# A first batch taken in token halves, with the fills of its weights shared out anew, products of zeros in two idle stretches, a reordered queue and an own buffer for the last result

## The edit

The load of the first x is two DMAs of two token tiles each, and the moments, the inverse deviation, the normalization, the transposes and the splits of batch 0 go by these halves. The hi and lo weights of k, q and g become one tensor each; VectorE fills the rows of ones of k and q in one memset, ScalarE the zeros of all lo weights and of g's hi weight, and a small DMA the row of v, in place of seven memsets and a copy on VectorE. The large load of constants moves from ScalarE's queue to the end of SyncE's. Both centrings of q get banks of their own and come ahead of the first k projection. TensorE gets eight products of zeros at the start and fourteen behind the last transposes of the attention output. The last batch's result goes to a buffer of its own, and the store of the one before is issued by ScalarE. The queues of all engines are reordered: the second half of g's projections of a batch, with what goes with it, opens the next `body`, and within `body` and `final` products, roundings and gates swap places. The diff is cut; the rest of it is such swaps, the wiring of semaphores, and the row of constants.

```diff
         sbank = bank[7]
-        wbank = (dbank, sbank)
...
         def _(sp):
-            sp.dma_start(x_in[:, :, :], x_v[0]).then_inc(ld_x, 16)
+            for h in range(2):
+                sp.dma_start(x_in[:, tiles(h), :], x_v[0][:, tiles(h), :]).then_inc((half0["ld"], ld_x)[h], 16)
...
+            sp.dma_start(cst[:, 2 * P:], consts[0:P, :]).then_inc(ld_cst, 16)
...
             for h in range(2):
...
-                sp.dma_start(out_v[B - 1][:, tiles(h), :], y_out[:, tiles(h), :]).then_inc(st_out, 16)
+                sp.dma_start(out_v[B - 1][:, tiles(h), :], last_y[:, tiles(h), :]).then_inc(st_out, 16)
             sp.wait_ge(st_out, 16 * (B + 1))
...
-                i = "kqgv".index(n)
-                dst, src = wbank[half], w_f[n][:, HALF * half:HALF * half + HALF]
+                dst, src = wbank[n][half], w_f[n][:, HALF * half:HALF * half + HALF]
                 pe.wait_ge(ld_ident, 16)
                 pe.wait_ge(ld_w[n], 16)
-                need(pe, w_lo_ready, i, 2, half - 1)
+                if n in "gv":
+                    pe.wait_ge(w_lo_ready, {"g": 1, "v": 5}[n] + half)
                 if n == "q":
                     for a in range(2):
...
+            def transpose_x0(h):
+                pe.wait_ge(ld_ident, 16)
+                for t in range(NT)[tiles(h)]:
+                    pe.wait_ge(xn_ready, t + 1)
+                    mm = pe.transpose(abank[h][:, P * t:P * t + P], xn[:, t, :], ident)
+                mm.then_inc((half0["tr"], xt_tr)[h], 1)
+            def warm(n, dst):
+                for _ in range(n):
+                    pe.matmul(dst[:, :], zt[:, 0, :, :].rearrange("p g w -> p (g w)"),
+                              zt[:, :, :, :].rearrange("p t g w -> p (t g w)"), start=True, stop=True)
+            def warm_start():
+                pe.wait_ge(zt_zero, 1)
+                warm(8, sbank)
+            def warm_end():
+                warm(14, last_k[1])
             def project_k(b, par, i):
                 t, half = i // 2, i % 2
                 first = isinstance(b, int) and b == 0
                 cols = slice(HALF * half, HALF * half + HALF)
-                if i == 0:
+                if first and i == 0:
+                    pe.wait_ge(half0["hi"], 1)
+                    pe.wait_ge(half0["lo"], 1)
+                elif i == (4 if first else 0):
                     need(pe, xthi_ready, b, 1, 1)
                     need(pe, xtlo_ready, b, 1, 1)
-                if first and i < 2:
+                if first and i < 4:
                     pe.wait_ge(w_lo_ready, i + 1)
...
             def first():
+                warm_start()
+                transpose_x0(0)
                 centre("k", 0)
-                transpose_x(0)
                 centre("k", 1)
+                transpose_x0(1)
+                centre("q", 0)
+                centre("q", 1)
                 project_k(0, 0, 0)
                 project_k(0, 0, 1)
                 project_k(0, 0, 2)
                 project_k(0, 0, 3)
-                centre("q", 0)
                 project_k(0, 0, 4)
                 project_k(0, 0, 5)
+                project_k(0, 0, 6)
+                centre("g", 0)
+                centre("g", 1)
+                project_k(0, 0, 7)
                 add_ktx(0, 0)
-                centre("q", 1)
-                project_k(0, 0, 6)
-                project_k(0, 0, 7)
                 add_ktx(0, 1)
                 add_ktx(0, 2)
-                centre("g", 0)
-                centre("g", 1)
                 project_q(0, 0, 0)
                 project_q(0, 0, 1)
                 add_ktx(0, 3)
+                add_ktx(0, 4)
+                project_q(0, 0, 2)
                 centre("v", 0)
-                project_q(0, 0, 2)
                 project_q(0, 0, 3)
                 centre("v", 1)
-                add_ktx(0, 4)
+                add_ktx(0, 5)
+                add_ktx(0, 6)
                 project_q(0, 0, 4)
                 project_q(0, 0, 5)
-                transpose_wm()
-                add_ktx(0, 5)
-                add_ktx(0, 6)
                 add_ktx(0, 7)
                 project_q(0, 0, 6)
                 project_q(0, 0, 7)
                 ktv(0, 0)
                 ktv(0, 1)
                 project_g(0, 0, 0)
+                transpose_wm()
+                denominators(0)
                 project_g(0, 0, 1)
-                denominators(0)
-                transpose_x(1)
                 project_g(0, 0, 2)
-                transpose_den(0)
                 project_g(0, 0, 3)
-                project_g(0, 0, 4)
-                project_g(0, 0, 5)
-                transpose_z(0)
-                project_g(0, 0, 6)
-                project_g(0, 0, 7)
             def body(b, par, two):
+                transpose_den(b - 1)
+                transpose_x(b)
+                project_g(b - 1, 1 - par, 4)
+                project_g(b - 1, 1 - par, 5)
+                transpose_z(b - 1)
+                project_g(b - 1, 1 - par, 6)
+                project_g(b - 1, 1 - par, 7)
...
+                project_out(B - 1, 2)
                 tail_r(B - 2)
-                numerators(B - 1, 3, abank, spare=2)
-                project_out(B - 1, 2)
+                project_out(B - 1, 3)
                 tail_v(B - 2)
-                project_out(B - 1, 3)
                 project_out(B - 1, 4)
+                project_out(B - 1, 5)
                 tail_mix(B - 2)
-                project_out(B - 1, 5)
                 project_out(B - 1, 6)
                 project_out(B - 1, 7)
                 end_attn(0)
                 end_attn(1)
+                warm_end()
                 end_x2(0)
                 end_x2(1)
+                end_r(0)
                 end_k(0)
                 end_k(1)
-                end_r(0)
                 end_r(1)
                 end_v(0)
+                end_mix(0)
                 end_v(1)
-                end_mix(0)
                 end_mix(1)
...
+            def zero_rows(dst, s):
+                act.activation(dst[C - DW:C, :, :], zero[C - DW:C, 0:1].rearrange("p (a n) -> p a n", a=1)
+                               .to_broadcast([DW, dst.shape[1], dst.shape[2]]), ACT.Copy).then_inc(s, 1)
+            def zero_lo():
+                zero_rows(kqg_lo[:, :, :], lo_rows)
+            def zero_g():
+                zero_rows(kqg_hi[:, 2:3, :], g_rows)
...
                     act.activation(wv_aug[0:C - 1, heads, 0:D], src.rearrange("p (h d) -> p h d", d=D),
                                    ACT.Copy).then_inc(wv_ready, 1)
                 else:
-                    act.wait_ge(fills, 1 + i)
+                    if n == "k":
+                        act.wait_ge(one_rows, 1)
+                    if n == "g":
+                        act.wait_ge(g_rows, 1)
...
+            def end_store():
+                act.wait_ge(y_ready, B - 1)
+                act.dma_start(out_v[B - 2], y_out[:, :, :]).then_inc(st_out, 16)
...
                 act.activation(r_t[:, tokens(h)], last_r[h][:, tokens(h)], ACT.Tanh, scale=0.5).then_inc(last["r"], 1)
             act.dma_start(cst[:, 0:2 * P], fill).then_inc(ld_ident, 16)
-            act.dma_start(cst[:, 2 * P:], consts).then_inc(ld_cst, 16)
+            act.dma_start(wv_aug[C - 1:C, :, :],
+                          consts[P:P + 1, 0:H * KVW].rearrange("a (h w) -> a h w", w=KVW)).then_inc(ld_rows, 16)
             def first():
+                zero_lo()
+                zero_g()
                 round_w("k", 0)
+                round_w("k", 1)
+                split_xt0(0)
+                split_xt0(1)
                 split_x(0)
-                split_xt(0, 0)
-                round_w("k", 1)
+                round_w("q", 0)
+                round_w("q", 1)
                 exp_k(0, 0)
-                round_k(0, 0)
                 exp_k(0, 1)
                 exp_k(0, 2)
+                round_k(0, 0)
                 exp_k(0, 3)
...
-            def fill_w(n, row):
-                dve.memset(w_hi[n][C - DW:C, :].bitcast(F32), row)
-                dve.memset(w_lo[n][C - DW:C, :].bitcast(F32), 0.0).then_inc(fills, 1)
-            def fill_wv():
-                dve.memset(wv_aug[C - DW:C, :, 0:D], 0.0)
-                dve.wait_ge(ld_ident, 16)
-                dve.tensor_copy(wv_aug[:, :, D:KVW], ident[:, C - 1:C].rearrange("p (h w) -> p h w", h=1)
-                                 .to_broadcast([P, H, KVW - D])).then_inc(wv_rows, 1)
+            def fill_rows():
+                dve.memset(kqg_hi[C - DW:C, 0:2, :].bitcast(F32), 1.0).then_inc(one_rows, 1)
             def rest_w(n, half):
                 i = "kqg".index(n)
                 cols = slice(HALF * half, HALF * half + HALF)
                 dve.wait_ge(w_hi_ready, 2 * i + half + 1)
-                dve.tensor_tensor(w_lo[n][0:C - 1, cols], wbank[half][0:C - 1, :],
+                dve.wait_ge(lo_rows, 1)
+                dve.tensor_tensor(w_lo[n][0:C - 1, cols], wbank[n][half][0:C - 1, :],
```

(251 more changed lines are left out.)

146 lines of the change are left out of this document (68 added, 78 removed).

## What the kernel has to compute

```python
q, k = elu(xn @ Wq) + 1, elu(xn @ Wk) + 1            # xn = _layernorm(x), 16 heads of 64
v, g = xn @ Wv, sigmoid(xn @ Wg + bg)
kv = einsum('bhnd,bhne->bhde', k, v);  k_sum = k.sum(axis=-2)
z = 1.0 / clip(einsum('bhnd,bhd->bhn', q, k_sum), 1e-06)
out = einsum('bhnd,bhde->bhne', q * SCALE, kv) * z[..., None] * g
x = x + _layernorm(merge_heads(out) @ Wo)
y = _layernorm(x);  y_prev = y shifted by one token
r = sigmoid((mu_r * y + (1 - mu_r) * y_prev) @ W_r)
k2 = square(relu((mu_k * y + (1 - mu_k) * y_prev) @ W_k))
x = x + _layernorm(r * (k2 @ W_v))
```

## Baseline

| | before |
|---|---|
| median of 3 runs | 393.33 us (392.52 to 393.8) |
| profiled execution: its own time, its span | 392.86 us, 391.0 us |
| TensorE busy | 365.7 us (94% of the span) |
| VectorE busy | 282.9 us (72%) |
| ScalarE busy | 268.3 us (69%) |
| GpSimd busy | 230.0 us (59%) |
| chain that ended last | TensorE 85%, VectorE 7%, ScalarE 3%, issue 2%, DMA 2% |

### Its profile

One profiled execution on the slowest core, in us unless ns is written; L12 is line 12 of the kernel. 1 busy time (PEld: TensorE's weight loads), 2 busy tenths in 40 slices (PEclk: granted clock), 3 DMA queues, 4 the chain that ended last, 5 costly groups with the idle time before them and its releaser, 6 DMA issues.

```text
span 391.0 us, 6894 instructions
## 1 busy us (share of the span) xinstructions
PE 365.7 (94%) x1933; PEld 239.6 (61%) x1933; DVE 282.9 (72%) x713; ACT 268.3 (69%) x481; POOL 230.0 (59%) x250
## 2 busy tenths in 40 slices
PE   2999999999999999999999999999999999999934
PEld 1656665766656765666656765666656765664512
DVE  6698498658866787768866787768866787578665
ACT  1775986569665895678765896669765987468531
POOL 1453368626765576556775576566775567525933
PEclk9999999999999999999999999999999999999958
DMA  8400100100000200002000200002000100001001
GB/s 312 111 0 3 54 2 0 56 1 1 2 2 1 80 3 1 2 14 68 0 0 0 80 0 0 0 0 83 1 2 0 54 3 1 2 0 54 2 2 54
DMA packets 16491, 10.22 MB, mean 26 GB/s; under 512 B 2000, under 2 KB 15824, under 8 KB 16464
## 3 DMA queue, kind: packets, MB, share of 16 engines
q1 hardware_dynamic: 16176, 9.12, 7.9%
q10 hardware_dynamic: 288, 0.79, 0.6%
HBM read 7.80 MB, written 2.10 MB: 25 GB/s over the span
## 4 chain that ended last, share of the span: by engine, by line
PE 85%; DVE 7%; ACT 3%; issue 2%; DMA 2%; POOL 0%; DVEq 0%; SPq 0%; ACTq 0%; POOLq 0%
PE bank L259 21%; PE bank L260 18%; PE bank L261 18%; PE bank L416 8%; PE bank L265 5%; PE bank L379 4%; PE bank L401 3%; DVE k L1185 2%; PE bank L342 2%; PE bank L447 2%; DMA tail<-in_L_attn_Wk_dram 2%; PE bank L451 2%; PE bank L456 2%; ACT e L776 1%; PE bank L468 1%
## 5 line engine op out<-in xcount | busy, mean ns | idle before, releaser
L1619 POOL TENSOR_TENSOR o_lo<-gate_out,o_hi 128x512 fp32r<-128x512 f32 x64 | 80.9, 1286 | 38.9 <-ACT o_hi L820 38.8
L1613 POOL TENSOR_TENSOR k_lo<-k,k_hi 128x512 fp32r<-128x512 f32 x64 | 82.2, 1305 | 35.7 <-ACT k_hi L782 28.6
L790 ACT ACTIVATE e<-bank,minus 128x512 f32<-128x512 f32 x64 | 43.1, 686 | 27.0 <-PE bank L261 26.8
L1191 DVE SCALAR_TENSOR_TENSOR q<-e,bank 128x512 f32<-128x512 f32 x64 | 42.4, 681 | 26.4 <-ACT e L790 26.3
L820 ACT ACTIVATE o_hi<-gate_out 128x512 fp32r<-128x512 f32 x64 | 40.3, 630 | 28.8 <-DVE gate_out L1240 19.3
L1234 DVE SCALAR_TENSOR_TENSOR gate_out<-gate_out,bank 128x512 f32<-128x512 f32 x64 | 41.8, 682 | 12.6 <-PE bank L401 12.4
L1240 DVE TENSOR_TENSOR gate_out<-gate_out,bank 128x512 f32<-128x512 f32 x64 | 41.6, 681 | 10.2 <-PE bank L416 10.1
L1185 DVE SCALAR_TENSOR_TENSOR k<-e,bank 128x512 f32<-128x512 f32 x64 | 42.8, 685 | 8.1 <-ACT e L776 7.5
L801 ACT ACTIVATE gate_out<-bank,bias 128x512 f32<-128x512 f32 x64 | 43.4, 693 | 7.0 <-PE bank L261 6.7
L776 ACT ACTIVATE e<-bank,minus 128x512 f32<-128x512 f32 x64 | 42.8, 685 | 7.3 <-PE bank L261 6.2
L1580 POOL TENSOR_TENSOR var_eps<-mv,eps 128x4 f32<-128x4 f32 x29 | 5.8, 200 | 57.6 <-DVE mv L1115 57.6
(11 more groups left out here) (144 smaller groups left out, 788.0 us busy)
## 6 DMA issues: line engine op xcount, KB each, us to landing
x_in<-in_L_attn_x_dram SPq DMA_DIRECT2D x8, 256.0 KB, 3.1
x_res<-in_L_attn_x_dram SPq DMA_DIRECT2D x8, 256.0 KB, 3.2
out_dram<-y_out SPq DMA_DIRECT2D x7, 256.0 KB, 2.3
cst<-in_consts_dram ACTq DMA_DIRECT2D x1, 640.0 KB, 6.1
tail<-in_L_attn_Wk_dram SPq DMA_DIRECT2D x1, 512.0 KB, 6.3
tail<-in_L_attn_Wq_dram SPq DMA_DIRECT2D x1, 512.0 KB, 6.8
tail<-in_L_attn_Wg_dram SPq DMA_DIRECT2D x1, 512.0 KB, 7.6
tail<-in_L_attn_Wv_dram SPq DMA_DIRECT2D x1, 512.0 KB, 8.5
```

Of the source, the lines that this page charges most:

```text
L790: act.activation(e[:, c % RING, :], ybank[c % 2][:, :], ACT.Exp, bias=minus1[:, 0:1]).then_inc(eq_ready, 1)
L1191: dve.scalar_tensor_tensor(q[:, c, :], e[:, c % RING, :], 1.0, ybank[c % 2][:, :], ALU.min, ALU.max).then_inc(q_ready, 1)
L1613: pool.tensor_tensor(k_lo[:, i % RING, :], k[:, i % RING, :], k_hi[:, i % RING, :].bitcast(F32), ALU.subtract).then_inc(klo_ready, 1)
L1619: pool.tensor_tensor(o_lo[:, c % RING, :], o[:, c, :], o_hi[:, c % RING, :].bitcast(F32), ALU.subtract).then_inc(olo_ready, 1)
```

## On the chip

Faster: a run takes 1.7% less time than it did.

The changed kernel takes 386.87 us (median of 4 runs, 385.74 to 386.99) against 393.11 us (4 runs): a ratio of 0.9834, 95% interval 0.9809 to 0.9859, or 6.2 us less.

The account below looks back on a forecast made before the run. The prediction took TensorE to set the pace between 50 and 350 us, so gains had to come from start and end: 3.5 + 1.3 = 4.8 us, giving 388.5 us, range 385.8 to 391.3.

Parts of the forecast that it names:

- the main place: Start of the kernel, up to the product with v's weight: at most 5.7 us to gain, 3.5 us counted.
- waits of TensorE: Start, first k projection to product with v's weight: about 3 us of waits, mostly on VectorE, whose chain carries fills.
- q's two centrings: Start: 1.8 us of centring moves ahead of the first k projection, into time that TensorE idles.
- an earlier first k projection: Start: the first k projection, at 12.17 us before, begins perhaps 0.9 us earlier.
- That discount: Start: 3.5 us counted of at most 5.7, because ScalarE must still round and exponentiate every piece.
- The estimate of centrings at 0.9 us: Start: each of six centrings taken as four passes of 0.23 us, 5.5 us for all six.
- the fills: Start: fills of 0.91 us in VectorE's chain, which TensorE mostly waits on; the change takes them off VectorE.
- A side reason: Start: k projection only perhaps 0.9 us earlier, since ScalarE's new zero fills hold up the rounding of k.
- The end: 1.3 us counted: Last channel mix: at full clock half-size products take 2.2 us less, transposes some 0.2 less; 1.3 us counted.
- the risk: End: fourteen products of zeros fill only 3.2 us of more than 7 idle, so the clock may still fall.
- The later batches: 0 counted: Between 50 and 350 us: TensorE is busy 49.75 of 50 us, so reordering `body` can win little; 0 entered.
- The way to no gain: Seven later batches: 0.7 us of new TensorE waits each, 4.9 together, time stays 393.4 us; within 0.3% given 0.07.

## Review

### Why the prediction came out as it did

The prediction was 388.5 us, 4.8 us of gain, with a range of 385.8 to 391.3; measured were 386.87 us and 6.2 us. Direction, range and the main place were right; the terms were not sized right.

**Main cause: the start, as predicted, but larger.** The forecast counted 3.5 us of at most 5.7 us up to the product with v's weight (waits of TensorE, q's two centrings, and an earlier first k projection), because ScalarE would still have to round and exponentiate every piece. That discount was the mis-sized term. The product with v's weight started at 31.73 us instead of 37.27 us, 5.5 us earlier, and with three parts of the start undone together (fills on VectorE, the old order of the first batch, no products of zeros) the kernel took 392.36 us, 5.5 us more than the changed one. ScalarE held up little: TensorE was busy 9.95 of the 10 us from 20 to 30 us. The 72 products of 0.23 us and the centrings of 0.86 us (six before, four after) leave, as an estimate, 3.4 of 25.1 us before and 0.6 of 20.6 us after, from the first k projection to that product. So the waits gave 2.8 us, q's two centrings 1.7 us and the earlier projection 1.0 us: nearly all of the 5.7. The estimate of centrings at 0.9 us held.

The 5.5 us of the traces are in part luck of the profiled execution. In the four traces of kernels with the instructions of this start, the product with v's weight came at 31.73, 31.97, 33.10 and 33.14 us, 4.1 to 5.5 us earlier than before. Each is more than the 3.5 us counted.

**Which part of the start.** The forecast named the fills first and the early centring of q second, and left the eight products of zeros out of the sum. Put back alone, the fills cost 3.2 us, the old order 3.4 us, and leaving out the products of zeros 1.6 us. No part is the cause by itself. With the fills back, the chain ran over VectorE's memsets; with the old order back it left TensorE from 22.8 to 29.1 us; without the zeros the two centrings of k took 3.67 us instead of 1.72. Each undoing makes another chain the longest, so the three sum to 8.2 us but are worth 5.5 together. The load of the first x in halves stayed in all of these runs; with the three undone it gained nothing at this point (37.60 against 37.27 us), and what it adds beside them no run shows.

**A side reason was wrong.** The forecast had ScalarE's zero fills hold up the rounding of k. From the trace of the changed kernel by time, ScalarE's second fill and the rounding of k:

```profile
6.09 1.04 ACT L774 ACTIVATE whi<-zero 32x1024 fp32r<-32x1024 f32 x1
...
8.36 0.60 ACT L797 ACTIVATE whi<-bank 127x512 fp32r<-127x512 f32 x1 [1.24 <-PE bank L290]
```

The fills are done at 7.13 us, and the rounding waits 1.24 us more for TensorE's centring. The step of 0.9 us came out at 1.0 us all the same, by luck.

**The end: 1.3 us counted, 0.3 us measured.** The clock fell again, which the forecast had named as the risk. From the trace of the changed kernel by time: TensorE's transposes and half products, ScalarE's normalization of the last but one batch (L920) and its tanh of the last half (L959), and VectorE's gating of that half (L1420).

```profile
364.40 3.45 PE L318 MATMUL bank<-zt 128*128 128x512 f32 x14
...
370.08 0.44 PE L499 MATMUL bank<-cst,tail 128*128 128x128 f32 x2 [2.23 <-DVE tail L1388]
...
372.34 3.46 PE L503 MATMUL bank<-tail,wm_t 128*128 128x256 f32 x8 [0.61 <-DVE tail L1405]
...
375.58 1.50 ACT L920 ACTIVATE n<-bank,nmr,rstd 128x128 f32<-128x128 f32 x4
...
376.95 0.40 ACT L959 ACTIVATE tail<-bank 128x256 f32<-128x256 f32 x1
...
377.08 0.60 PE L503 MATMUL bank<-k_act,wm_t 128*128 128x256 f32 x2
...
378.09 0.40 DVE L1420 SCALAR_TENSOR_TENSOR mix_t<-tail,bank 128x256 f32<-128x256 f32 x1
```

The zeros end at 367.85 us; the transposes 2.2 us later still run at full clock (0.44 us for two), but the first four products over half of the tokens (eight records) run at half speed, 0.86 us each. The first half of the tokens reached its last transposes 0.9 us earlier, counted from the attention output, but from there to the end of the span it took 7.1 us instead of 6.5, and 7.1 to 7.4 us in every other trace with the new order of the end. That order is what the forecast did not see. The second half's last product stands behind the first half's transposes in TensorE's queue and ends at 377.68 us, its tanh stands behind L920 in ScalarE's and ends at 377.35 us, and VectorE gates this half only at 378.09 us, behind the first half's moments. Which of the three costs the 0.6 us no run separates; the tanh is not what ended last.

The 0.3 us are a figure of two executions: in the seven traces that have the fourteen products of zeros, the stretch from the attention output to the end took 20.4 to 21.5 us, against 20.71 before. With these products left out, the time was 386.83 us, no different.

**The later batches: 0 counted, 1.3 us measured.** From one product with v's weight to the next, a batch in the loop takes 44.06 us instead of 44.21, and the stretch from the last of them to the last attention output gains 0.7 us. With the old order of the later batches put back, and the second batch's normalization where it was before, the kernel took 388.79 us, 1.9 us more. The forecast entered 0 because TensorE was busy 49.75 of 50 us; that left little, but not nothing. Where in a batch the 0.15 us lie, no run shows.

**The way to no gain did not come.** The forecast's strongest case against a gain had seven later batches with 0.7 us of new waits each. Of the seven distances between the products with v's weight, five became 0.15 to 0.32 us shorter; the first and the last became 0.14 and 0.25 us longer.

### What to carry to other kernels

Where several engines set a start in turn, undo the parts one by one and all together: single undoings show which parts are necessary, and only the joint one shows what they are worth. A part that an edit moves across a queue's seam is to be followed to both neighbours: with one normalization moved ahead of one wait on VectorE, the time fell by 1.3 us (390.07 to 388.79). An idle stretch that is filled for its first half only can still leave the clock down for what comes after: here the products of zeros ended at 367.85 us, and the products from 372.34 us on ran at half speed.

### What the runs showed of the hardware

Products of zeros raise TensorE's clock: behind eight of them, the two centrings of k took 1.72 us, and without them 3.67. But when it rises differs between executions of the same instructions. In the changed kernel the eight products took 3.44 us and the next two centrings 1.72; in the kernel that differs only at the end, 3.78 and 2.79 us, and the first product with v's weight came 1.4 us later (33.07 against 31.66 us by its first record). This can be one reason why the profiled execution of the changed kernel lies 1.1 us below its median; its other executions have no trace. The Trainium skill's page "TensorE: Matmul & The Clock Gate", section "What's actually happening", says that the window in which activity is counted runs freely and is not reset when a kernel starts. The two traces are in keeping with that; neither shows the window itself.

The granted clock in the records is 1.00 from 0 us on in both executions, although products of 512 columns took 0.43 us there (3.44 us for eight) and 0.23 us later. So at this kernel's start the products' own durations tell the speed, the granted clock does not.

ScalarE writes rows of zeros at the side: 32x1024 elements in 1.04 us, where VectorE's memset of the same shape took 0.91 us in the kernel before. Here the slower fill cost nothing: the rounding behind it waited another 1.24 us for TensorE.
